# First feed-forward: the low part of a bias row on a second partition of the high part's tile, and one product over both rows

## The chip, the cores and the metric

The program runs on one core of a Trainium2 chip. Its engines work side by side and are tied together by semaphores: PE (TensorE, the products), DVE (VectorE), ACT (ScalarE), POOL (GpSimd) and SP, whose queue issues the transfers. The metric is the time of one execution on the device, in microseconds. Three runs of the kernel before took 987.18, 988.42 and 990.62 us; the median is 988.42 us.

## The reference

Four sequences of 512 tokens of 256 numbers pass through two layers, each an attention and a feed-forward, each with a layer norm, a scale, a shift and a gate. The change lies in the feed-forward of the first layer:

```python
amp = sigmoid(x @ amp_w + amp_b)
ph = tanh(x @ ph_w + ph_b) * pi
h = (cos(ph) + sin(ph)) * amp
for l in range(2):
    e = h @ ent_w[l] + ent_b[l]
    ent = e @ ent_pw[l] + ent_pb[l]
    h = layer_norm(h + ent, ln3_g[l], ln3_b[l])
    t = einsum('bsd,pdf->pbsf', h, path_w[l]) + path_b[l]
    mod = cos(phase[l]) + sin(phase[l])
    interf = sum(t * mod, axis=0)
    h = layer_norm(h + interf, ln4_g[l], ln4_b[l])
```

Each of the four layer norms is preceded by something linear in `h`, so the kernel folds all of it ahead of time into one 256x256 weight and one bias row of 256 numbers per layer norm.

## The kernel before

The feed-forward's loop is thus four **stages** (0 to 3), each "product with a 256x256 weight, plus a bias row, then normalise". A stage is done for the four sequences b = 0 to 3 in turn, and the sixteen pairs are the **units** u = 4 * stage + b. A unit has four **tiles** of 128 tokens. All numbers are held as a high and a low half of 16 bits (`wst_hi`, `wst_lo` for the weight, `fT_hi`, `fT_lo` for the turned input, `hT_hi`, `hT_lo` in stage 0).

- **PE** (lines 1664 to 1694): for every tile six products (two halves of the contraction, three pairs of high and low), and then two more that add the bias row: `ones16` (one partition, 128 ones) with `brow_hi`, and with `brow_lo`, both on partition 0. All eight go into half a PSUM bank. Unit u of stages 1 to 3 waits until the transposed input of unit u - 4 has landed (`s_fT[b]`).
- **DVE** (`statistics`, `low`, `gated`): after a unit's tiles it takes their statistics and the variance (L1830 to L1837), then, for the unit before, the low half of the normalised numbers (`xn_lo`, L1844). In the last stage `gated` multiplies by the gate and adds to the residual `x` (L1852, L1857) in place of that.
- **POOL** raises the variance to the power -1/2 (L1467), **ACT** writes the high half (`xn_hi`, L1570).
- **SP** (`turn`, L1423) issues for each unit one transpose of `xn_hi` and one of `xn_lo`, in that order. Between unit 3 and unit 4 it also issues the loads of the next layer's weights (L1429 to L1431).

The bias rows themselves are made earlier. For each of the four, PE makes a row in PSUM (`stage_row`), ACT centres it and writes `brow_hi` (L1519), and DVE writes the rest of it to `brow_lo` (L1762). Rows 0 and 1 are made while PE still does the products `z(2)` and `z(3)`; rows 2 and 3 are the last thing before stage 0. The order on each engine is the order of the code; nothing reorders it.

After the four stages DVE runs straight into the next layer's layer norm (L278), and PE next transposes what that gives (L334) and projects it with `wq1` (L99).

Of the kernel before, what the change touches and what calls it, by code (L numbers as in the profile page):

```python
# [19 lines left out]
F16 = mybir.dt.float16  # L20
I32 = mybir.dt.int32
ALU = mybir.AluOpType
ACT = mybir.ActivationFunctionType
# [3 lines left out]
P = 128  # L27
B, S, D = 4, 512, 256
# [14 lines left out]
WS = 16.0  # L43
# [59 lines left out]
def build(nc, A):  # L103
    k = Kit(nc)
# [5 lines left out]
    def place(name, shape, dt, at=None):  # L110
        n = 1
        for d in shape[1:]:
            n *= d
        n *= 2 if dt == F16 else 4
        if at is None:
            at = cur[0]
            cur[0] = (at + n + 31) & ~31
        assert at + n <= nc.sbuf_usable_end, (name, at + n)
        t = k.at(name, shape, dt, at)
        return t, at, at + ((n + 31) & ~31)  # L120

    def new(name, shape, dt):
        return place(name, shape, dt)[0]
# [10 lines left out]
    cols = new("cols", [P, NCOL], F32)  # L134
    modT = new("modT", [P, 2, 12, B], F32)
    ident = new("ident", [P, P], F32)
    ones16 = new("ones16", [1, P], F16)
    mhalf = new("mhalf", [P, NT], F32)
    stats = new("stats", [P, NT, 6], F32)
    mean = new("mean", [P, NT], F32)  # L140
# [18 lines left out]
    def layout(start):  # L159

        p = [start]

        def f(name, shape, dt):
            t, _, p[0] = place(name, shape, dt, p[0])
            return t
        f.pos = p
        return f
# [75 lines left out]
    def load_gate(sp, layer, which, sem):  # L243

        r0 = (layer * 2 + which) * B * KT
        src = gate_rows[r0:r0 + B * KT, :].rearrange("r d -> (r d)")
        return sp.dma_start(gate[:], bass.AP(tensor=src.tensor, offset=src.offset, ap=[[0, P], [1, B * D]])
                            ).then_inc(sem, 16)
# [390 lines left out]
    with nc.Block() as block:  # L639
        @block.sync  # L640
        def _(sp):
# [22 lines left out]
                         ).then_inc(s_lut, 16)  # L664

            def step(n, r, last, **_):
                if last:
                    return
# [51 lines left out]
        def _(g):  # L720
# [29 lines left out]
            alibi_of(0, 0)  # L750

            def step(n, r, b, next_of, boundary, bias, last, **_):
                if next_of is not None:
                    if not (n == 0):
# [503 lines left out]
    for sem in started:  # L1258
# [10 lines left out]
    wrow = b2a("wrow", [1, D], F32)  # L1269
# [9 lines left out]
    b2 = layout(WO)  # L1279
    wst_hi = b2("wst_hi", [P, 4, KT, D], F16)  # L1280
    wst_lo = b2("wst_lo", [P, 4, KT, D], F16)
    brow_hi = b2("brow_hi", [1, 4, D], F16)
    brow_lo = b2("brow_lo", [1, 4, D], F16)
    AFTER = b2.pos[0]
    gg = b2("gg", [P, B, D], F32)
# [35 lines left out]
                           "stage_w_lo", "bias_row_psum", "bias_row_copied", "bias_row_mean", "bias_row_centred",  # L1321
                           "bias_row_hi", "bias_row_lo", "ln_gains"))
    s_hlo1 = k.sem("sine_lo1")
    (s_wrap, s_sin, s_gg, s_xb, s_h, s_hhi, s_hlo, s_mm, s_st, s_ve, s_rs, s_xh, s_xl, s_xm, s_xb2) = (
        k.sem(n) for n in ("wrapped", "sine", "gate_ln4", "x_bias", "sine_times", "sine_hi", "sine_lo", "stage_mm",
                           "stage_stats", "stage_vareps", "stage_rstd", "stage_xn_hi", "stage_xn_lo", "stage_gated",
# [5 lines left out]
    def stage_of(u):  # L1332
        return u // B, u % B

    def stage_bank(b, t):
        return bank[2 * b + t // 2][:, (t % 2) * D:(t % 2 + 1) * D]
# [10 lines left out]
    def weight_done(i):  # L1347
        return KT * (W_ORDER.index(i) + 1)

    def w_bank(i):  # L1350
        return bank[4 + i // 2]
# [54 lines left out]
    with nc.Block() as block:  # L1406
        @block.sync
        def _(sp):
            sp.dma_start(brows[0:LE * PWN, :], A["rows"][:, R_PATHB * D:R_PHASE * D].rearrange(
                "o (r d) -> (o r) d", d=D)).then_inc(s_brows, 16)  # L1410
            sp.dma_start(brows[LE * PWN:, :], A["rows"][:, R_ENTPB * D:R_PATHB * D].rearrange(
                "o (r d) -> (o r) d", d=D)).then_inc(s_brows, 16)
            sp.wait_ge(s_browm, 1)
            sp.dma_start(browm[0:LE * PWN, :], sine_rows).then_inc(s_brows, 16)
            load_gate(sp, 0, 1, s_gate2)
            sp.dma_start(entwT[1][:], A["entwT"][:, 1]).then_inc(s_ent[1], 16)
            sp.dma_start(entpw[1][:], A["entpw"][:, 1]).then_inc(s_ent[1], 16)

            def turn(u):
                st, b = stage_of(u)  # L1420
                for src, dst, sem in ((xn_hi, fT_hi, s_xh), (xn_lo, fT_lo, s_xl)):
                    sp.wait_ge(sem, TB * u + TB)
                    sp.dma_start_transpose(dst[:, b, :, :, :].rearrange("p t c q -> p (t c) q"),  # L1423
                                           src[u % 2][:].rearrange("p t d -> p (t d)")).then_inc(s_fT[b], 16)
            sp.wait_ge(s_rlo, 4)
            sp.wait_ge(s_wlo2, 4 * KT)
            for u in range(B):
                turn(u)
            sp.dma_start(wq1[:], A["wqkv1"]).then_inc(s_wq1, 16)  # L1429
            sp.dma_start(wo1[:], A["wout1"]).then_inc(s_wq1, 16)  # L1430
            sp.dma_start(boutb[:], bass.AP(tensor=A["rows"].tensor, offset=R_BOUT * D, ap=[[0, P], [1, D]])  # L1431
                         ).then_inc(s_bout, 16)
            for u in range(B, 3 * B):
                turn(u)
            sp.wait_ge(s_xb, NT)
            load_gate(sp, 1, 0, s_gate3)
            sp.wait_ge(s_gate3, 16)
            sp.wait_ge(s_bout, 16)
# [42 lines left out]
        def _(act):  # L1481
# [28 lines left out]
            def bias_row(i):  # L1510
                ps = w_bank(i)[0:1, 0:D]
                act.wait_ge(s_rmm, i + 1)
                if i:
                    act.wait_ge(s_rlo, i)
                act.activation(wrow[:], ps, ACT.Copy, accum_out=rsum[:, i:i + 1]).then_inc(s_rf, 1)
                act.wait_ge(s_rmean, i + 1)
                act.activation(wrow[:], wrow[:], ACT.Identity, bias=rmean[:, i:i + 1]).then_inc(s_rc, 1)
                act.wait_ge(s_rc, i + 1)
                act.activation(brow_hi[:, i, :], wrow[:], ACT.Copy, scale=WS).then_inc(s_rhi, 1)  # L1519

            def sine(b):
                act.wait_ge(s_wrap, 2 * b + 2)
# [18 lines left out]
            weight_hi(0)  # L1541
            z_act(2)
            bias_row(0)
            bias_row(1)
            act.preload_act_table(ACT.Sin)
            sine(0)
# [9 lines left out]
            weight_hi(2)  # L1556
            sine(3)
            bias_row(2)
            bias_row(3)
            sine_hi(3)  # L1560

            for u in range(3 * B):
                st, b = stage_of(u)
# [4 lines left out]
                for t in range(TB):  # L1568
                    i = b * TB + t
# [26 lines left out]
        def _(pe):  # L1596
# [66 lines left out]
            for u in range(NU):  # L1663
                st, b = stage_of(u)
                if st == 0:
                    pe.wait_ge(s_hlo, b + 1)
                    pe.wait_ge(s_hlo1, b + 1)
                    if b == 0:
                        pe.wait_ge(s_wlo2, weight_done(0))
                        pe.wait_ge(s_rlo, 1)  # L1670
                        pe.wait_ge(s_act2, 4 * LASTB)
                    if b == 1:
                        pe.wait_ge(s_act2, 4 * B)
                    if b == 2:
                        pe.wait_ge(s_rf, 4)
                else:
                    pe.wait_ge(s_fT[b], 32 * st)
                    if b == 0:
                        pe.wait_ge(s_wlo2, weight_done(2))
                        pe.wait_ge(s_rlo, st + 1)  # L1680
                for t in range(TB):
                    tok = b * S + t * P
                    terms = []
                    for c in range(KT):
                        if st == 0:
                            hh, hl = hT_hi[:, c, tok:tok + P], hT_lo[:, c, tok:tok + P]
                        else:
                            hh, hl = fT_hi[:, b, t, c, :], fT_lo[:, b, t, c, :]
                        wh, wl = wst_hi[:, st, c, :], wst_lo[:, st, c, :]
                        terms += [(hh, wh), (hh, wl), (hl, wh)]  # L1690
                    terms += [(ones16[:, :], br[:, st, :]) for br in (brow_hi, brow_lo)]
                    for i, (a, w) in enumerate(terms):
                        ins = pe.matmul(stage_bank(b, t), a, w, start=(i == 0), stop=(i == len(terms) - 1))
                    ins.then_inc(s_mm, 1)
# [26 lines left out]
        def _(v):  # L1721
# [13 lines left out]
            for t in range(TB):  # L1735
                i = LASTB * TB + t
# [22 lines left out]

            def row_lo(i):  # L1760
                v.wait_ge(s_rhi, i + 1)
                v.scalar_tensor_tensor(brow_lo[:, i, :], wrow[:], WS, brow_hi[:, i, :], ALU.mult, ALU.subtract  # L1762
                                       ).then_inc(s_rlo, 1)
            def wrap(b):

# [37 lines left out]
            wrap(2)  # L1803
            row_mean(0)
            row_lo(0)
            row_mean(1)
            row_lo(1)
            sine_times(0)
            sine_times(1)
# [6 lines left out]
            weight_lo(2)  # L1816
            row_mean(2)
            row_lo(2)
            row_mean(3)
            row_lo(3)  # L1820
# [465 lines left out]
```

## Time and profile before

| what | value |
|---|---|
| median of three runs | 988.42 us (987.18 to 990.62) |
| the profiled execution's own time | 989.59 us |
| its span, first to last instruction | 987.8 us |
| mean granted TensorE clock | 0.962 |
| PE busy | 908.5 us, 92% |
| DVE busy | 751.4 us, 76% |
| the four stages on PE | 675.5 to 744.7 us of the span |

The profile is one execution. Its own time is 1.8 us longer than its span. A timeline row gives the start of a group of instructions, how long it was busy, the engine, the source line, the operation and the tiles it writes and reads; in square brackets stands how long the engine had been idle before it, and what ended that idle time. The start of one product less the start of the one before tells what it costs PE in a stream; the duration of a single product (0.27 us) is longer than that step, because products overlap.

### The profile page before, as it was taken

To read this page: it belongs to the slowest core of one execution; us is meant where nothing else is said; L and a number is where in the kernel's file an instruction comes from. 1 tells how busy PE (TensorE), PEld (TensorE's weight loads), DVE (VectorE), ACT (ScalarE), POOL (GpSimd) and SP (SyncE) were. 2 spreads that over 40 slices of the span, in tenths; PEclk is the share of its full clock that TensorE was granted. 3 is DMA by queue.
4 is the path that set the end of the run, shared out by engine and by line. 5 is a ranking of instruction groups with operands and counts; after the bars stand their busy time and mean duration, and the time that the engine had idled before them with its cause. 6 is when DMAs were issued, how large, how long until landed. Compare 5 with 4: busy or idle time off the path is not lost. (4 is left out here: it accounts for less than half of the span.)

```text
span 987.8 us, 17126 instructions
## 1 busy us (share of the span) xinstructions
PE 908.5 (92%) x5529; PEld 531.3 (54%) x5529; DVE 751.4 (76%) x1799; ACT 596.6 (60%) x1396; POOL 649.8 (66%) x818
## 2 busy tenths in 40 slices
PE   6998999999999999999999985979994979968998
PEld 4654556656555655555555552544552545534555
DVE  6778998898898889888888897654789745584322
ACT  4788778768868777787676882473331444424231
POOL 2668899989999999998898892213524423555321
PEclk9899999999999999999999996989996898989999
DMA  9455556534443334544354462201860000000001
GB/s 340 143 127 139 132 106 143 108 65 81 81 79 76 70 73 80 82 80 76 59 82 80 79 162 57 84 0 33 171 123 1 1 0 1 0 22 0 22 22 42
DMA packets 206664, 77.12 MB, mean 78 GB/s; under 512 B 198724, under 2 KB 198904, under 8 KB 205944
## 3 DMA queue, kind: packets, MB, share of 16 engines
q1 hardware_dynamic: 206584, 76.14, 35.2%
q8 instruction: 40, 0.66, 0.3%
q14 instruction: 40, 0.33, 0.1%
HBM read 25.74 MB, written 2.12 MB: 28 GB/s over the span
## 5 line engine op out<-in xcount | busy, mean ns | idle before, releaser
L767 POOL TENSOR_TENSOR parts<-prob,parts 128x512 f16<-128x512 f32 (+3 forms) x256 | 247.1, 984 | 10.5 <-ACT parts L854 0.3
L761 POOL TENSOR_SCALAR prob<-prob,sinv 128x512 f32<-128x512 f32 (+3 forms) x256 | 154.2, 602 | 65.4 <-DVE sinv L1063 45.0
L863 ACT ACTIVATE prob<-prob,smin 128x512 f32<-128x512 f32 (+3 forms) x256 | 140.5, 550 | 49.1 <-DVE smin L1044 49.0
L854 ACT ACTIVATE parts<-prob 128x512 f16<-128x512 f32 (+3 forms) x256 | 119.9, 468 | 56.3 <-POOL prob L761 49.9
L1044 DVE CUSTOM_DVE_ANT_0 prob<-bank,alibi 128x512 f32<-128x512 f32 (+3 forms) x256 | 110.9, 485 | 15.9 <-PE bank L99 10.7
L1251 PE MATMUL bank<-turned,v_hi 128*128 128x128 f16 (+3 forms) x512 | 104.4, 305 | 6.8 <-DMA turned<-parts 6.5
L99 PE MATMUL bank<-hT_hi,wqk_hi 128*128 128x512 f16 x256 | 98.1, 383 | 0.4 <-DVE hT_lo L535 0.2
L99 PE MATMUL bank<-hT_lo,wqk_hi 128*128 128x512 f16 x256 | 98.0, 383 | 0.0
L99 PE MATMUL bank<-hT_hi,wqk_lo 128*128 128x512 f16 x256 | 98.0, 383 | 0.0
L1014 DVE TENSOR_SCALAR onehot<-idx,entry,lutb 128x1072 f16<-128x1072 f16 x120 | 83.2, 734 | 0.1
L99 PE MATMUL bank<-k_hi,q_hi 128*128 128x512 f16 (+3 forms) x256 | 74.3, 303 | 6.4 <-DVE q_lo L973 6.3
L1236 PE MATMUL bank<-wo_hi,ctx_hi 128*128 128x256 f16 x256 | 70.7, 276 | 8.5 <-DVE ctx_lo L1059 5.4
L973 DVE SCALAR_TENSOR_TENSOR q_lo<-bank,bcol,q_hi 128x512 f16<-128x512 f32 x64 | 47.8, 747 | 39.9 <-ACT q_hi L831 39.5
L1251 PE MATMUL bank<-turned,v_lo 128*128 128x128 f16 (+3 forms) x256 | 78.0, 305 | 0.0
L99 PE MATMUL bank<-k_lo,q_hi 128*128 128x512 f16 (+3 forms) x256 | 77.5, 303 | 0.0
L99 PE MATMUL bank<-k_hi,q_lo 128*128 128x512 f16 (+3 forms) x256 | 74.1, 302 | 0.0
L1236 PE MATMUL bank<-wo_hi,ctx_lo 128*128 128x256 f16 x256 | 70.8, 276 | 0.0
L1236 PE MATMUL bank<-wo_lo,ctx_hi 128*128 128x256 f16 x256 | 70.7, 276 | 0.0
L747 POOL TENSOR_TENSOR alibi<-dist,slopes 128x512 f32<-128x512 f32 x64 | 66.3, 1037 | 0.1
L846 ACT ACTIVATE ctx_hi<-bank,bcol 128x512 f16<-128x512 f32 x64 | 43.4, 679 | 28.1 <-PE bank L1251 27.5
L1251 PEld LDWEIGHTS bank<-turned,v_hi 128*128 128x128 f16 x512 | 46.2, 99 | 23.3 <-DMA turned<-parts 10.5
L2105 POOL TENSOR_TENSOR mT_lo<-prod,mT_hi 128x512 f32 (+3 forms) x24 | 27.6, 1155 | 46.7 <-ACT mT_hi L2126 46.7
(302 smaller groups left out, 2401.9 us busy)
## 6 DMA issues: line engine op xcount, KB each, us to landing
stage<-in_wqk SPq DMA_DIRECT2D x8, 512.0 KB, 4.3
turned<-parts SPq DMA_TRANSPOSE x256, 2.9
idx<-in_idx SPq DMA_DIRECT2D x1, 2144.0 KB, 14.5
stage<-in_wv SPq DMA_DIRECT2D x4, 512.0 KB, 6.0
stage<-in_wo SPq DMA_DIRECT2D x4, 512.0 KB, 4.0
gate<-gate_rows SPq DMA_DIRECT2D x4, 512.0 KB, 4.2
wmod<-in_wmod SPq DMA_DIRECT2D x3, 512.0 KB, 7.7
wmod<-in_wmod SPq DMA_DIRECT2D x1, 1536.0 KB, 7.8
```

The lines of the kernel that those rows point to most:

```text
L99: ins = pe.matmul(out, a, b, start=(i == 0), stop=(i == len(terms) - 1), **kw)
L747: g.tensor_tensor(alibi[slot][:], dist[:], slopes[:, ds(head, 1)].broadcast_to([P, S]), ALU.mult).then_inc(s_alibi, 1)
L761: g.tensor_scalar(part, part, sinv[:, t:t + 1], PS, ALU.mult, ALU.mult).then_inc(s_norm, 1)
L767: g.tensor_tensor(prob_part(1, t), prob[:, SOFF[t]:SOFF[t] + (t + 1) * P], prob_part(0, t), ALU.subtract).then_inc(s_plo0, 1)
L846: act.activation(ctx_hi[:], ctx_bank[:, :], ACT.Identity, bias=bcol[:, ds(2 * H + out_h, 1)]).then_inc(s_chi, 1)
L854: act.activation(prob_part(0, t), prob[:, SOFF[t]:SOFF[t] + (t + 1) * P], ACT.Copy).then_inc(s_phi0, 1)
L863: act.activation(part, part, ACT.Exp, bias=smin[:, t:t + 1], scale=-1.0, accum_out=ssum[:, t:t + 1]).then_inc(s_exp, 1)
L973: v.scalar_tensor_tensor(q_lo[:], q_bank[:, :], bcol[:, ds(head, 1)], q_hi[:], ALU.add, ALU.subtract).then_inc(s_qlo, 1)
L1014: v.tensor_scalar(out, idx16[:, r * DCHUNK:(r + 1) * DCHUNK], entry[:, ds(m, 1)], lutb[:, 1 + part, ds(m, 1)], ALU.is_equal, ALU.mult).the ...
L1044: v.tensor_tensor_reduce(prob[:, SOFF[t]:SOFF[t] + w], score_out[t], alibi[r % 2][:, S - w:S], 1.0 / (WS * WS), 3e38, ALU.add, ALU.min, sm ...
L1236: ins = pe.matmul(oa[t // 2][:, (t % 2) * D:(t % 2 + 1) * D], ch[:, t * P:(t + 1) * P], wh[:, out_h, :], start=(out_first and t % 2 == 0 a ...
L1251: ins = pe.matmul(ctx_bank[:, j * P:512], vp[:, slot, j, col:col + HD], turned_part(part, j), start=(j == 3 and i == 0), stop=(j == 0 and ...
```

## The change

`brow` is a tile on two partitions. ACT writes the high part to partition 0, as it did. DVE still writes the low part to `brow_lo` on partition 0, since an engine works within a partition, and SP copies each low row to partition 1 of `brow` with a transfer of its own. `ones16` has two partitions of ones, and one product over two rows adds both parts. PE waits for the copies (`s_brow`), no longer for `s_rlo`.

```diff
-    ones16 = new("ones16", [1, P], F16)
+    ones16 = new("ones16", [2, P], F16)
...
-    brow_hi = b2("brow_hi", [1, 4, D], F16)
+    brow = b2("brow", [2, 4, D], F16)
     brow_lo = b2("brow_lo", [1, 4, D], F16)
...
+    s_brow = [k.sem(n) for n in ("bias_row_joined", "bias_rows_joined")]
...
-            sp.wait_ge(s_rlo, 4)
+            for i in range(4):
+                sp.wait_ge(s_rlo, i + 1)
+                sp.dma_start(brow[1:2, i, :], brow_lo[:, i, :]).then_inc(s_brow[i > 0], 16)
             sp.wait_ge(s_wlo2, 4 * KT)
...
-                act.activation(brow_hi[:, i, :], wrow[:], ACT.Copy, scale=WS).then_inc(s_rhi, 1)
+                act.activation(brow[0:1, i, :], wrow[:], ACT.Copy, scale=WS).then_inc(s_rhi, 1)
...
-                        pe.wait_ge(s_rlo, 1)
+                        pe.wait_ge(s_brow[0], 16)
...
-                        pe.wait_ge(s_rlo, st + 1)
+                        pe.wait_ge(s_brow[1], 48)
...
-                    terms += [(ones16[:, :], br[:, st, :]) for br in (brow_hi, brow_lo)]
+                    terms.append((ones16[:, :], brow[:, st, :]))
...
-                v.scalar_tensor_tensor(brow_lo[:, i, :], wrow[:], WS, brow_hi[:, i, :], ALU.mult, ALU.subtract
+                v.scalar_tensor_tensor(brow_lo[:, i, :], wrow[:], WS, brow[0:1, i, :], ALU.mult, ALU.subtract
                                        ).then_inc(s_rlo, 1)
```

In PE's order, the first tile of stage 0 before the change (`ones_55` is `ones16`):

```order
L1693 MATMUL bank<-wst_hi,hT_hi 128x256
L1693 MATMUL bank<-wst_lo,hT_hi 128x256
L1693 MATMUL bank<-wst_hi,hT_lo 128x256
L1693 MATMUL bank<-wst_hi,hT_hi 128x256
L1693 MATMUL bank<-wst_lo,hT_hi 128x256
L1693 MATMUL bank<-wst_hi,hT_lo 128x256
L1693 MATMUL bank<-brow_hi,ones_55 128x256
L1693 MATMUL bank<-brow_lo,ones_55 128x256
```

and the same tile after it:

```order
L1696 MATMUL bank<-wst_hi,hT_hi 128x256
L1696 MATMUL bank<-wst_lo,hT_hi 128x256
L1696 MATMUL bank<-wst_hi,hT_lo 128x256
L1696 MATMUL bank<-wst_hi,hT_hi 128x256
L1696 MATMUL bank<-wst_lo,hT_hi 128x256
L1696 MATMUL bank<-wst_hi,hT_lo 128x256
L1696 MATMUL bank<-brow,ones_55 128x256
```

Seven products stand where eight stood; this holds for all 64 tiles, and nothing else in PE's order differs. In SP's order, between the last load of stage weights and the first transposes, before the change:

```order
L1417 DMA entpw_10704<-in_entpw 128x2048
L1423 DMA_TRANSPOSE fT_hi<-xn_hi_10714 128x8x128 [waits stage_xn_hi,stage_w_lo,bias_row_lo]
L1423 DMA_TRANSPOSE fT_lo<-xn_lo_10716 128x8x128 [waits stage_xn_lo]
```

and after it:

```order
L1418 DMA entpw_10704<-in_entpw 128x2048
L1428 DMA brow<-brow_lo 1x16x16 [waits bias_row_lo] x4
L1424 DMA_TRANSPOSE fT_hi<-xn_hi_10714 128x8x128 [waits stage_xn_hi,stage_w_lo]
L1424 DMA_TRANSPOSE fT_lo<-xn_lo_10716 128x8x128 [waits stage_xn_lo]
```

Four small copies are new, each behind a wait for its low row; the first transpose stands behind the last of them, where it stood behind a wait for the last low row.

## Rows read from the trace of the kernel before

**Rows 1.** The profile page: busy time of the engines, and TensorE's granted clock by slice.
```profile
PE 908.5 (92%) x5529; PEld 531.3 (54%) x5529; DVE 751.4 (76%) x1799; ACT 596.6 (60%) x1396; POOL 649.8 (66%) x818
...
PEclk9899999999999999999999996989996898989999
```

**Rows 2.** Timeline, PE: start us, us, engine, line, op, out<-in, count; two tiles.
```profile
709.00 0.28 PE L1693 MATMUL bank<-wst_hi,fT_hi 128*128 128x256 f16 x1
...
709.55 0.27 PE L1693 MATMUL bank<-wst_hi,fT_lo 128*128 128x256 f16 x1
709.76 0.28 PE L1693 MATMUL bank<-brow_hi,ones 1*128 1x256 f16 x1
709.88 0.27 PE L1693 MATMUL bank<-brow_lo,ones 1*128 1x256 f16 x1
710.08 0.28 PE L1693 MATMUL bank<-wst_hi,fT_hi 128*128 128x256 f16 x1
```

**Rows 3.** Timeline, PE: first and last product of the stages, then what PE does next.
```profile
675.51 0.28 PE L1693 MATMUL bank<-wst_hi,hT_hi 128*128 128x256 f16 x1
...
744.44 0.27 PE L1693 MATMUL bank<-brow_lo,ones 1*128 1x256 f16 x1
754.39 2.21 PE L334 MATMUL bank<-ident,xq 128*128 128x128 f32 x8 [9.69 <-DVE xq L286]
```

**Rows 4.** Timeline, DVE: one whole unit between two waits, and the last stage.
```profile
731.78 0.76 DVE L1830 BATCH_NORM_STATS2 stats<-bank 128x6 f32<-128x256 f32 x2 [0.83 <-PE bank L1693]
...
732.94 1.66 DVE L1844 SCALAR_TENSOR_TENSOR xn_lo<-bank,rstd,xn_hi 128x256 f16<-128x256 f32 x4
...
736.10 0.76 DVE L1830 BATCH_NORM_STATS2 stats<-bank 128x6 f32<-128x256 f32 x2 [0.83 <-PE bank L1693]
...
744.76 1.41 DVE L1830 BATCH_NORM_STATS2 stats<-bank 128x6 f32<-128x256 f32 x4
...
749.72 1.39 DVE L278 BATCH_NORM_STATS2 stats<-x 128x6 f32<-128x256 f32 x4
```

**Rows 5.** Timeline, DMA queue of SP: a load of the next layer, transposes of unit 4.
```profile
701.34 0.58 SPq L1429 DMA_DIRECT2D wq<-in_wqkv  x1
...
702.92 1.24 SPq L1423 DMA_TRANSPOSE fT_hi<-xn_hi  x1
704.39 2.89 SPq L1423 DMA_TRANSPOSE fT_lo<-xn_lo  x1
```

**Rows 6.** Instructions of fT_lo: its twelve transposes, from issue to landing.
```profile
DMA to landing us min/median/max: 3.0/3.2/5.4
```

**Rows 7.** Timeline, ACT: the units that waited for a transpose to land.
```profile
709.83 1.57 ACT L1570 ACTIVATE xn_hi<-bank,rstd 128x256 f16<-128x256 f32 x4 [4.36 <-DMA fT_lo<-xn_lo]
...
730.50 1.57 ACT L1570 ACTIVATE xn_hi<-bank,rstd 128x256 f16<-128x256 f32 x4 [3.44 <-DMA fT_lo<-xn_lo]
```

**Rows 8.** Instructions that write brow_lo; below, time to landing of the sine rows.
```profile
L1762 DVE SCALAR_TENSOR_TENSOR brow_lo<-wrow,brow_hi x4: 412/412/414, 646.0 to 677.3; 1x256 f16<-1x256 f32 x4
...
DMA to landing us min/median/max: 3.8/3.8/3.8
```

**Rows 9.** Windows: us, busy of PE, PEld, DVE, ACT, POOL, PEclk, DMA share, GB/s.
```profile
675.50:744.70 69.20, 69.20 (x513) 39.20 (x512) 54.70 (x168) 23.39 (x57) 27.39 (x32) 1.00 0.60 117
...
746.00:748.00 2.00, 0.00 (x0) 0.00 (x0) 1.93 (x8) 0.00 (x0) 1.01 (x1) 1.00 0.00 0
748.00:750.00 2.00, 0.00 (x0) 0.00 (x0) 2.00 (x6) 0.00 (x0) 0.00 (x0) 0.66 0.01 4
```

**Rows 10.** Timeline, PE: products of 512 columns at either clock.
```profile
763.50 0.63 PE L99 MATMUL bank<-hT_lo,wq_hi 128*128 128x512 f16 x1
763.93 0.63 PE L99 MATMUL bank<-hT_hi,wq_lo 128*128 128x512 f16 x1
...
769.52 0.38 PE L99 MATMUL bank<-hT_lo,wq_hi 128*128 128x512 f16 x1
769.74 0.38 PE L99 MATMUL bank<-hT_hi,wq_lo 128*128 128x512 f16 x1
```

## The prediction

> **What bounds the kernel now.** I read the page first. PE is busy for 92% of the span at a clock that is nearly always granted in full [rows 1], but that is an average over parts with different limits, so the question is what ends last within the four stages. In the windows view of 675.5 to 744.7 us PE is busy for all of 69.20 us, DVE for 54.70, POOL for 27.39, ACT for 23.39, at a granted clock of 1.00 [rows 9]. That a busy PE is really streaming has to be read in its timeline: a tile begins at 709.00 and the next at 710.08 us, so a tile takes 1.08 us, and 64 tiles from 675.51 us [rows 3] come to 675.51 + 64 x 1.08 = 744.63 us. The last product begins at 744.44 [rows 3]. So PE is never late in these stages: no unit waited for its transposed input, and PE's stream alone sets their pace.
>
> Then DVE's timeline. In every unit it waits 0.83 us for PE before the second pair of statistics [rows 4]. The period is 736.10 - 731.78 = 4.32 us, four tiles of 1.08, so DVE has 4.32 - 0.83 = 3.49 us of work per unit. The wait at 736.10 us is its last one: it ends with unit 13. In the last stage a unit costs DVE more (the gated product and the addition to `x`), and from 736.10 on it runs through to the next layer's statistics at 749.72 us without a pause [rows 4]. PE meanwhile ends and stands idle 9.69 us until DVE has given it something to transpose [rows 3]. The end of the stages is therefore "PE's end of unit 13, plus DVE's work"; what PE saves in units 14 and 15 is worth nothing.
>
> Last the transposes. Unit 4's are slow: the load of the next layer's weights is issued at 701.34, the high transpose at 702.92, the low one at 704.39 us, and this one holds the queue 2.89 us [rows 5]. It lands 5.4 us after issue, against a median of 3.2 [rows 6], thus at 709.8 us, where ACT waited for it (709.83) [rows 7]. Unit 8, which reads it, begins at 710.08 us [rows 2]. The slack is 0.3 us.
>
> **What the change removes.** One product per tile. In the stream the steps from start to start are 0.21 us from the last full product to `brow_hi` (709.55 to 709.76), 0.12 to `brow_lo` (709.88), 0.20 to the next tile's first (710.08) [rows 2]. One of the two middle steps goes. I take it that both long steps stay, since one product of few rows still stands between full ones: 0.12 us per tile, tile 1.08 -> 0.96, unit 4.32 -> 3.84 us. The Trainium skill says in TensorEngine Tiling (Array Packing), Key Properties, that changing the tiling mode, not just the tile, drains TensorE. The trace agrees with that: steps of 0.20 and 0.21 us on either side of the rows' products against 0.11 between full ones (five steps from 709.00 to 709.55 us). By this rule two rows are still a small tile between full ones, both changes of mode stay, and the sum would be the same as by the rows; it speaks against hoping for the 0.3 us that a reader might take off from a product's own duration or from the whole group.
>
> The lone product between two long steps isn't in the trace. From below its saving could be 0 (if leaving the small mode waits for something that `brow_hi` now hides), from above 0.21 us (if the short step stays and a long one goes). The nearest row is the step itself, so 0.12 it is.
>
> Up to the end of unit 13 there are 14 units, 56 tiles: 56 x 0.12 = **6.7 us earlier**. The other eight tiles (1.0 us) are hidden under DVE, as worked out above.
>
> **What comes next when PE is faster.** DVE: 3.49 us of work in a unit of 3.84; it still waits, 0.35 us. In the last stage its chain from unit 13 on is unchanged: PE's end of unit 15 comes 7.68 us after that of unit 13, while DVE takes it up 744.76 - 736.10 = 8.66 us after [rows 4]. So DVE's chain moves as a whole.
>
> The transposes: unit 8 would be reached 32 tiles x 0.12 = 3.84 us earlier, at 706.24 us. SP's queue follows PE through DVE. Its loads and unit 4's high transpose hang on unit 4's end, 20 tiles from the start, and move by 2.4 us: the high transpose leaves at 700.5. The low one leaves when SP is free of it, 1.24 us later [rows 5] at 701.8 us. With 5.4 us to landing that is 707.2; if instead the loads in the rings set it, it lands 709.8 - 702.92 = 6.9 us after the high one leaves, 707.4. PE waits 1.0 to 1.2 us there: **1.1 us given back**. Bounds: 0 if the transposes get through faster with less behind them, and 2.4 if a delay like that of unit 9 falls on this one as well. (Unit 9's low transpose landed at 730.5 us [rows 7]; it was issued right after DVE's last low half, which by the pattern of 732.94 + 1.66 one unit later [rows 4] is at about 726.0, so it took 4.5, that is 1.3 over the median.) For unit 13, which starts at 675.51 + 52 x 1.08 = 731.67, that left 1.2 us; a unit's landing comes a fixed time after PE's end of the next unit, so the slack shrinks by two units' saving, 0.96, and 0.2 us remain. Ordinary transposes have 1.3 more. So only unit 8 waits.
>
> **What it adds.** Four copies on SP and a wait on PE. The first copy leaves when DVE's first low row ends, 646.0 + 0.4 us, the last when the fourth ends, 677.3 + 0.4 = 677.7 us [rows 8]. I take 3.8 us to landing, as for another transfer of a few rows [rows 8]: 650.2 and 681.5 us. The Trainium skill gives about 2.0 us fixed cost for one DMA, on the path issued by GpSimd (DMA: Bandwidth & Descriptors, Anatomy of one DMA); these copies go through SP's queue, so the row is used; by the page they would be there earlier still. PE needs the first at 675.51 us [rows 3], 25 us later, and the others at the start of stage 1, 675.51 + 16 x 0.96 = 690.9 us, 9 us later. On PE everything of stages 1 to 3 is queued behind that wait, and it costs nothing as long as these 9 us last. On SP the copies stand ahead of the first transpose, which waits for `xn_hi` of unit 0; DVE and ACT aren't through with that before PE's unit 0 ends at 679.4, while SP is free from about 678. Nothing moves there. The second partition of ones is written once at the start, by the same instruction.
>
> **The sum.** -6.7 + 1.1 = **-5.6 us**. On the profiled execution: 989.59 - 5.6 = 984.0 us. This execution lies 1.17 us above the median of the three runs; on the median it is 988.42 - 5.6 = **982.8 us**, which I forecast. Everything behind the stages hangs on DVE's chain and should shift as it is. A change within 0.3% (3.0 us) is about what can't be told from none here.
>
> **The rivals.**
> - *No pause at unit 8.* The load and the transposes get through a microsecond sooner. For: it is only 1.1 us of lateness. Against: the load is tied to unit 3's end, so it moves along. 988.42 - 6.7 = 981.7 us.
> - *The transposes become the bound.* Slack of 0.2 at unit 13, and a delay of 1.3 us that may fall on any transfer. If one such delay falls on unit 4's and the others cost a little, 2.4 to 2.6 us are given back: 988.42 - 6.7 + 2.6 = 984.3 us. Against: ordinary transposes keep 1.5 us of slack.
> - *The removed step isn't saved.* The long step behind the rows' product grows by what was saved, since the lone product has no other of its kind ahead of it. Tile stays 1.08: 988.4 us. For: the trace never shows a lone 16-bit product of few rows. Against: the step before `brow_hi` and that after `brow_lo` look alike, which speaks for a fixed price at each change.
> - *Slower: the clock falls within the stages.* With one product in seven at few rows and a pause at unit 8, the grant might go to half there. Price: a 512-column product steps 0.43 us at the low clock and 0.22 at the full one [rows 10], so one of 256 columns costs 0.107 us more, seven 0.75 us per tile. From 5.6 / 0.75 = 8 tiles on, all is lost; if it holds for one stage (16 tiles, 12.0 us), 994.8 us. Against: after PE's end at 744.7 us the clock still reads 1.00 up to 748 and falls only in the window after it [rows 9], so a pause of 1.1 us isn't enough by that; and the share of products with few rows goes down, from 2 in 8 to 1 in 7.
>
> **How the numbers follow.** Forecast 0.60; no pause 0.13; transposes bound 0.15; step not saved 0.08; clock 0.04. The likeliest value is 982.8. "Faster by over 0.3%" means under 985.45: all but little of the first three, 0.84. "Within 0.3%": the case of the step that isn't saved and a tail of the transposes, 0.12. Slower, 0.04. Range: from 981.7 (no pause) less 1.2 for the scatter of a median (the runs shown lie 1.2 below to 2.2 above theirs), 980.5, to 984.3 (transposes) plus 2.0, 986.3 us. Outside are the last two cases and some scatter.
>
> **What would show it.** Starts of tiles 0.96 us apart, with steps of 0.21 and 0.20 about the one row product: right; 1.08 would be the third rival. DVE's wait before the second pair of statistics 0.35 us in place of 0.83. PE idle about 1.1 us ahead of stage 2's first product, released by unit 4's low transpose, and nowhere else. The copies landing before 682 us, with no wait for them. Ahead of the next layer's first transpose PE idles 9.69 + (7.7 - 6.7) = 10.7 us. DVE reaches the next layer's statistics at 749.72 - 5.6 = 744.1 us. The prediction fails if PE waits at several units, if the granted clock leaves 1.00 between 675 and 738 us, or if the part behind 744 us changes its length by over 1 us.

## The result, and the profile after

The changed kernel took 984.53 us (median of nine runs, 980.22 to 985.72) against 989.48 us for the kernel before on the same chip (nine runs, 987.18 to 993.11). The ratio is 0.9944, with a 95% interval of 0.9926 to 0.9962: 0.38% to 0.74% faster, 3.8 to 7.3 us. Against the median of 988.42 us shown ahead, the forecast was 982.8 us (range 980.5 to 986.3).

| profiled execution, us | before | after | difference |
|---|---|---|---|
| own time | 989.59 | 980.22 | -9.4 |
| span | 987.8 | 978.4 | -9.4 |
| up to stage 0's first product | 675.51 | 673.22 | -2.3 |
| from there to the next layer's first statistics ("the stages") | 74.21 | 69.19 | -5.0 |
| from there to the end | 238.1 | 236.0 | -2.1 |

The profiled execution was the fastest of the nine. So its -9.4 us isn't the effect; the middle row is what the change does where it was made, and the other two are taken up below.

PE's timeline of the changed kernel, around the start of unit 8 (columns as in [rows 2]):

```profile
702.37 0.28 PE L1696 MATMUL bank<-wst_hi,fT_hi 128*128 128x256 f16 x1
...
702.92 0.27 PE L1696 MATMUL bank<-wst_hi,fT_lo 128*128 128x256 f16 x1
703.13 0.28 PE L1696 MATMUL bank<-brow,ones 2*128 2x256 f16 x1
703.34 0.28 PE L1696 MATMUL bank<-wst_hi,fT_hi 128*128 128x256 f16 x1
...
704.10 0.28 PE L1696 MATMUL bank<-brow,ones 2*128 2x256 f16 x1
705.37 0.28 PE L1696 MATMUL bank<-wst_hi,fT_hi 128*128 128x256 f16 x1 [0.99 <-DMA fT_lo<-xn_lo]
...
736.25 0.28 PE L1696 MATMUL bank<-brow,ones 2*128 2x256 f16 x1
747.08 2.21 PE L334 MATMUL bank<-ident,xq 128*128 128x128 f32 x8 [10.55 <-DVE xq L286]
```

The tile from 702.37 to 703.34 takes 0.97 us, where [rows 2] show 1.08. On both sides of the bias product the step is 0.21 us, as before; between the two steps only the short one of 0.12 has gone. Then PE waits 0.99 us for a transpose of unit 4, as it never did before. At the end it stands idle 10.55 us, where [rows 3] had 9.69.

DVE's timeline answers to [rows 4]:

```profile
721.02 0.76 DVE L1833 BATCH_NORM_STATS2 stats<-bank 128x6 f32<-128x256 f32 x2 [0.40 <-PE bank L1696]
...
728.80 0.76 DVE L1833 BATCH_NORM_STATS2 stats<-bank 128x6 f32<-128x256 f32 x2 [0.40 <-PE bank L1696]
...
742.41 1.40 DVE L278 BATCH_NORM_STATS2 stats<-x 128x6 f32<-128x256 f32 x4
```

Its wait per unit is 0.40 us and no longer 0.83, and from the last of these waits to the next layer's statistics it takes 742.41 - 728.80 = 13.61 us, as before (749.72 - 736.10 = 13.62). So DVE's chain moved as a whole.

SP's queue answers to [rows 5], and the instructions of the two tiles to [rows 6, 8] (for a tile: line, engine, count, shortest/median/longest ns, first and last start):

```profile
696.88 0.58 SPq L1432 DMA_DIRECT2D wq<-in_wqkv  x1
...
698.47 1.25 SPq L1424 DMA_TRANSPOSE fT_hi<-xn_hi  x1
699.76 2.98 SPq L1424 DMA_TRANSPOSE fT_lo<-xn_lo  x1
...
L1424 SPq DMA_TRANSPOSE fT_lo<-xn_lo x12: 1232/1232/2985, 684.3 to 727.8; - x12
DMA to landing us min/median/max: 3.0/3.2/5.6
...
L1428 SPq DMA_DIRECT2D brow<-brow_lo x4: 497/518/638, 644.7 to 675.4; - x4
DMA to landing us min/median/max: 1.6/1.9/2.6
```

The low transpose behind the load again holds the queue for 3 us and lands 5.6 us after issue, at 705.4, just when PE goes on. The four copies land within 2.6 us, the last by 678; PE has no wait for them.

### The profile page after: what moved, and what is told of

It is laid out like the page before. It is cut to its first block and busy times, and to the rows that moved or that the text cites. A ratio compares the mean times of both kernels' runs of the same rounds, so it can differ in the third digit from the quotient of the medians.

```text
span 978.4 us, 17002 instructions
## 1 busy us (share of the span) xinstructions
PE 893.8 (91%) x5465; PEld 527.5 (54%) x5465; DVE 751.8 (77%) x1799; ACT 596.6 (61%) x1396; POOL 650.2 (66%) x818
## 5 line engine op out<-in xcount | busy, mean ns | idle before, releaser
L767 POOL TENSOR_TENSOR parts<-prob,parts 128x512 f16<-128x512 f32 (+3 forms) x256 | 247.1, 984 | 10.5 <-ACT parts L854 0.3
```

The lines of the kernel that those rows point to most:

```text
L767: g.tensor_tensor(prob_part(1, t), prob[:, SOFF[t]:SOFF[t] + (t + 1) * P], prob_part(0, t), ALU.subtract).then_inc(s_plo0, 1)
```

## The experiments

All comparisons are with the kernel before on the same chip. "Stages" is the time from stage 0's first product to the next layer's first statistics, in the profiled execution of each kernel.

| kernel | stages, us | PE's waits in them, us | behind them, us | ratio to before (95%) | median, us |
|---|---|---|---|---|---|
| before | 74.2, again 74.2 | none | 238.1, 238.1 | 1.0013 (0.9997 to 1.0029) for the repeat | 988.8 |
| the changed kernel | 69.2, 69.2, 69.7 | 1.0, 0.9, 1.4 | 236.0, 236.25, 235.85 | 0.9944 (0.9926 to 0.9962); 0.9953 (0.9934 to 0.9971) | 984.5; 983.1 |
| before, loads early | 74.2 | none | 238.2 | 1.0002 (0.9982 to 1.0022) | 988.8 |
| changed, loads early | 68.3 | none | 237.4 | 0.9933 (0.9916 to 0.9949) | 981.3 |
| changed, every second tile turned | 67.6 | 3.2 | 238.1 | 0.9940 (0.9916 to 0.9965) | 981.9 |
| changed, 128 rows | 67.6 | 7.4 | 238.1 | 0.9944 (0.9926 to 0.9962) | 983.1 |
| before, 128 rows | 68.1 | 3.2 | 237.3 | 0.9944 (0.9925 to 0.9962) | 982.5 |
| changed, 128 rows, loads early | 63.7, again 63.6 | 4.8, 4.5 | 235.0, 235.05 | 0.9862 (0.9833 to 0.9891); 0.9882 (0.9856 to 0.9907) | 974.3; 976.3 |
| the same, three pairs of buffers | 63.6 | 4.6 | 235.3 | 0.9881 (0.9855 to 0.9908) | 976.8 |
| before, 128 rows, loads early | 64.1 | 0.6 | 238.0 | 0.9898 (0.9858 to 0.9939) | 977.5 |

The part behind the stages has the same instructions in all of these kernels, and yet its length differs by up to 3 us; "What is behind the stages" below takes this up. So a ratio isn't the gain in the stages alone.

### Is the pause at unit 8 the load's doing?

```diff
+            sp.dma_start(wq1[:], A["wqkv1"]).then_inc(s_wq1, 16)
+            sp.dma_start(wo1[:], A["wout1"]).then_inc(s_wq1, 16)
+            sp.dma_start(boutb[:], ...).then_inc(s_bout, 16)
             for u in range(B):
                 turn(u)
-            sp.dma_start(wq1[:], A["wqkv1"]).then_inc(s_wq1, 16)
-            sp.dma_start(wo1[:], A["wout1"]).then_inc(s_wq1, 16)
-            sp.dma_start(boutb[:], ...).then_inc(s_bout, 16)
```

> The changed kernel, with the three loads of the next layer's weights and bias issued ahead of unit 0's transposes, where SP idles, and no longer between units 3 and 4. 'Stages' is the time from stage 0's first product to the next layer's first statistics: 74.2 us before, 69.2 us in the changed kernel. Theory (the load delays unit 4's transposes, and that is PE's one pause, 0.99 us): no wait of PE in the stages, stages 68.2 us, 1.0 us less than the changed kernel's. Rival 1 (unit 4's transposes are late by themselves, for instance because units 0 to 3 pile up in the queue): the pause stays, stages 69.2. Rival 2 (the load, moved, delays unit 0's transposes instead): a pause of up to 1 us at unit 4, stages 69.2 or above.

PE's waits in this kernel from 670 to 750 us (engine, line, what it waited for; total us, times, longest):

```profile
PE bank L334 <- DVE xq L286: 10.6, 1, 10.6
PE bank L334 <- DVE tq L295: 0.8, 1, 0.8
PE bank L1647 <- ACT wrow L1518: 0.6, 1, 0.6
```

No wait for a transpose is left, and the stages took 68.3 us, 0.9 less. The load goes out at 676.67 and the first transpose at 683.66 us, so there was room. Both rivals fall. The whole kernel shows nothing of it: the part behind the stages is 1.4 us longer than in the changed kernel's first profile, and the ratio of 0.9933 can't be told from 0.9944. The same move in the kernel before:

> The kernel before, with the same three loads moved in the same way. Theory (before, PE's stream set the pace and unit 8 had 0.3 us of slack, so the load cost nothing): stages 74.2 us, time as before within 0.3%. Rival (the load slows the engines as such, over SBUF): stages shorter by some tenths to 1 us here too.

Stages 74.2 us, ratio 1.0002: nothing. The load has a price only since PE is faster, as the slack of 0.3 us in [rows 2, 7] said.

### Where do the two long steps come from?

```diff
-    ones16 = new("ones16", [2, P], F16)
+    ones16 = new("ones16", [P, P], F16)
-    brow = b2("brow", [2, 4, D], F16)
+    brow = b2("brow", [P, 4, D], F16)
+            g.memset(brow[:], 0.0).then_inc(s_bzero, 1)
+                    act.wait_ge(s_bzero, 1)
```

> The changed kernel, with the bias tile and the ones on 128 partitions (rows 2 to 127 of the bias tile are zeroed once), so that the bias product has the same form as the six others. Theory (the two long steps of 0.21 us about the bias product come from the change between products of 128 rows and products of few rows): steps of 0.11 us throughout, tile 7 x 0.11 = 0.77 us, PE's unit 3.1 us, below DVE's work of 3.49 per unit, so DVE sets the pace: 14 units x (4.32 - 3.49) = 11.6 us less than before, with some 2 us given back at unit 8, stages about 64.7 us. Rival 1 (the long steps come from the accumulation group's start and stop, or from reading the small tiles): tile stays 0.97 us, stages 69.2. Rival 2 (no slack in the transposes): PE waits at most units, stages 66 to 68.

PE's timeline of that kernel, and its waits for transposes (below):

```profile
678.89 0.27 PE L1700 MATMUL bank<-wst_hi,hT_lo 128*128 128x256 f16 x1
679.00 0.27 PE L1700 MATMUL bank<-brow,ones 128*128 128x256 f16 x1
679.11 0.27 PE L1700 MATMUL bank<-wst_hi,hT_hi 128*128 128x256 f16 x1
...
679.76 0.27 PE L1700 MATMUL bank<-brow,ones 128*128 128x256 f16 x1
...
PE bank L1700 <- DMA fT_lo<-xn_lo: 7.4, 5, 3.4
```

The product over 128 rows, 126 of them zeros, adds 0.11 us to its tile, which takes 0.76 us (679.00 to 679.76); six products alone would be 0.65. With two rows the tile took 0.97, so there the same sum of numbers added 0.32 us. The steps are those of the change from 128 rows to few and back. Rival 1's figure (0.97) falls; whether the small tile itself or the change beside it makes the long steps, the experiment after the next tells. But the stages took 67.6 us, not 64.7: PE waited five times, 7.4 us in all. Rival 2 had the length right ("66 to 68"), though PE waited at five of twelve units and not at most of them; I had counted 2 us for the load and nothing for the others.

There is a second loss in the same profile. Behind the wait of 3.4 us at unit 8 PE's steps are twice as long for a while, and the granted clock reads 0.50 there (two rows of the timeline, then windows, columns as in [rows 9]):

```profile
710.43 0.28 PE L1700 MATMUL bank<-wst_hi,fT_hi 128*128 128x256 f16 x1 [3.44 <-DMA fT_lo<-xn_lo]
...
711.56 0.42 PE L1700 MATMUL bank<-brow,ones 128*128 128x256 f16 x1
711.77 0.42 PE L1700 MATMUL bank<-wst_hi,fT_hi 128*128 128x256 f16 x1
...
709.00:710.00 1.00, 0.00 (x0) 0.00 (x0) 0.12 (x1) 0.00 (x0) 0.80 (x1) 1.00 1.14 136
...
712.00:713.00 1.00, 1.00 (x6) 0.74 (x5) 1.00 (x3) 0.55 (x3) 0.00 (x0) 0.50 0.00 0
```

The same happens behind the wait of 2.05 us at unit 4 (0.50 from 694 to 696 us). It holds in every profile with such a wait: all seven waits of 2.0 us or more (this kernel twice; once each the kernel with every second tile turned, the kernel before with full rows, both profiles with full rows and early loads, and that with three pairs of buffers) are followed by some 3 us at 0.50; none of the waits of up to 1.4 us is. Much of the gain on PE is kept back by the transposes and by this. The time of the whole kernel (0.9944) can't be told from the changed one's, also because the part behind the stages took 238.1 us here and 236.0 there.

> The kernel before (two bias products, no copies), with both bias tiles and the ones on 128 partitions, zeroed beyond row 0. Theory: eight products of one form, tile 8 x 0.11 = 0.88 us, PE's unit 3.5 us, as much as DVE's work of 3.49; stages about 64.7 us, as with one product over full rows, since DVE and the transposes set the pace in both. Rival (the number of products is what counts): stages at 74.2 or above 69.2 us, longer than the changed kernel's.

The same edit made to the kernel before (both bias tiles on 128 partitions, two products). Its timeline:

```profile
680.39 0.27 PE L1698 MATMUL bank<-wst_hi,hT_lo 128*128 128x256 f16 x1
680.50 0.27 PE L1698 MATMUL bank<-brow_hi,ones 128*128 128x256 f16 x1
680.61 0.27 PE L1698 MATMUL bank<-brow_lo,ones 128*128 128x256 f16 x1
680.72 0.27 PE L1698 MATMUL bank<-wst_hi,hT_hi 128*128 128x256 f16 x1
...
681.59 0.27 PE L1698 MATMUL bank<-wst_hi,hT_hi 128*128 128x256 f16 x1
```

Eight products in 0.87 us (680.72 to 681.59), less than seven take with a bias product of two rows (0.97). The stages took 68.1 us, not the 64.7 I expected, for the same reasons as above (three waits, 3.2 us, one of them 2.1 us and followed by the lower clock), but near the 67.6 with one product. The rival falls: this kernel still does all that the change took away, its stages are 1.1 us shorter than the changed kernel's, and its ratio is the same, 0.9944.

A second cut at the same question leaves the two rows and alters only what stands beside them:

```diff
-                    terms.append((ones16[:, :], brow[:, st, :]))
+                    terms.insert(0 if t % 2 else len(terms), (ones16[:, :], brow[:, st, :]))
```

> The changed kernel, but in every second tile the two-row bias product stands first in its group and not last, so that the bias products of two tiles stand side by side and PE changes between products of 128 rows and of two rows once a tile and no longer twice. Theory (each change costs 0.1 us): two tiles take 2 x 0.97 - 0.2 = 1.74 us, a unit 3.5 us, as much as DVE's work; stages 67.6 to 68.3 us, as with full rows, with PE waiting for transposes at several units. Rival (the long step comes from the two-row product as such, whatever stands beside it): tile 0.97, stages 69.2 us.

```profile
680.75 0.27 PE L1696 MATMUL bank<-wst_hi,hT_lo 128*128 128x256 f16 x1
680.95 0.39 PE L1696 MATMUL bank<-brow,ones 2*128 2x256 f16 x2
681.27 0.28 PE L1696 MATMUL bank<-wst_hi,hT_hi 128*128 128x256 f16 x1
...
682.69 0.39 PE L1696 MATMUL bank<-brow,ones 2*128 2x256 f16 x2
```

In this view of PE the two bias products stand in one row ("x2"). From pair to pair it is 682.69 - 680.95 = 1.74 us for two tiles, to the hundredth what was expected. A pair costs 0.20 + 0.32 = 0.52 us (from 680.75 to 680.95, and on to 681.27) and has one long step on either side: two long steps for two tiles, where the changed kernel has four. So the long step comes from the change beside the small product, not from the small product as such. The rule of the Trainium skill that the prediction named (TensorEngine Tiling (Array Packing), Key Properties: changing the tiling mode drains TensorE) agrees with both runs, at 0.1 us for each change of kind; that products of one or two rows run in another tiling mode, the profile doesn't show. The stages took 67.6 us, as expected, with two waits (0.4 and 2.8 us) and not several.

### What bounds the stages once PE has room?

> Bias product over 128 rows (126 of them zero), and the next layer's loads issued ahead of unit 0's transposes. With full rows alone the stages took 67.6 us, with PE waiting five times for transposes, 7.4 us in all and 3.4 at most. Theory (the longest of these waits is the load's, the others are the transposes' own time at DVE's pace): the 3.4 us wait goes, most others stay, stages 65 us (64 to 66), PE waiting 3 to 5 us. Rival (the waits are all the load's aftermath, since a late unit makes the next ones late): PE waits under 1 us, stages 62.6 us, DVE's work alone.

128 rows and the early loads together: 63.7 us. The wait of 3.4 us at unit 8 went and that of 2.0 us at unit 4 stayed; the total fell from 7.4 to 4.8, but the stages lost 3.9 us and came 0.3 below the 64 that I had given as the least. With the long wait one of the two stretches at 0.50 of the clock went as well, which I hadn't counted. The rival fell too: the waits didn't go under 1 us, and yet the stages were only 1.1 us above DVE's work alone (62.6). Why waits of 4.8 us should cost 1.1, the kernel with two products shows:

> The kernel before with full bias tiles (two products of 128 rows, no copies) and the next layer's loads ahead of unit 0's transposes. Theory (once all products have one form, DVE and the transposes set the pace, and the second bias product costs nothing that shows): stages 64.0 us (63.7 to 64.4), within 0.3% of the kernel with one full-row product and early loads. Rival (64 products more on PE, 64 x 0.11 = 7 us, are on the path at least in part): stages 66 us or more.

Here PE waits for transposes only 0.6 us and the stages take 64.1 us. The waits of PE for transposes and of DVE for PE in the stages:

```profile
PE bank L1698 <- DMA fT_lo<-xn_lo: 0.6, 2, 0.3
DVE stats L1835 <- PE bank L1698: 0.6, 3, 0.2
```

with two full bias products, and with one:

```profile
PE bank L1700 <- DMA fT_lo<-xn_lo: 4.8, 5, 2.0
DVE stats L1837 <- PE bank L1700: 0.9, 1, 0.9
```

In both kernels DVE waits for PE less than 1 us in all, so DVE sets the pace. A PE that is faster than DVE waits more and ends at the same place: the second product, 64 x 0.11 = 7 us of PE's time, moved the stages by 0.4 us. So with full rows, what the change removes is worth next to nothing in the stages. For the whole kernel it is open: the ratios, 0.9862 (0.9882 in a repeat) and 0.9898, have overlapping intervals, but the part behind the stages took 235.0 us with one product, twice, and 238.0 with two.

> The same, with a third pair of buffers for the normalised halves that are transposed, so that ACT and DVE no longer wait for the transposes of two units ago but of three. Theory (at DVE's pace the two buffers are what ties units together): ACT has no waits for transposes, DVE runs nearly without pause, stages 63 us (62.5 to 64). Rival (the chain from a unit's products over statistics, normalising and transposes to its next stage is too long for a cycle of four units): PE still waits 3 us or more for transposes, stages 65 us, as without the third pair.

A third pair of `xn_hi` and `xn_lo`, placed on `tanh`, which is dead by then. ACT's waits for transposes, 18.9 us with two pairs, are gone from the view, and nothing came of it: 63.6 us, as with two pairs (63.7 and 63.6), and PE still waits 4.6 us. My theory falls and the rival stands, in that the buffers were not the tie. That 63.6 lies in the theory's range of 62.5 to 64 is no support for it: both theory and rival were set against the 65 us then expected of the kernel with two pairs.

> One bias product over 128 rows and the loads issued early, once more and with more rounds: stages 63.7 us, 1.2 to 1.5% less than before in all.

63.6 us and 0.9882 (0.9856 to 0.9907), 1.2% less than before: it repeats. At 0.9 to 1.7% less over both rounds of measuring, this version beats both kernels. Of its 12 to 14 us, 10.5 are in the stages and 3 behind them.

### What is behind the stages, and ahead of them

> The changed kernel itself, once more, beside the others on one chip. Theory (the gain lies in the stages and is fixed by the order of the code; what lies ahead and behind varies with the granted clock from execution to execution): stages 69.2 us again with one pause of 1.0 us ahead of stage 2, time before the stages anywhere in 673 to 678 us, after them 236 to 238 us. Rival (the change also shortens what is behind the stages, 236.0 us in its first profile against 238.1 of before): 236.0 again, within 0.2.

Stages 69.2 us, one wait of 0.9 us, and 236.25 us behind them. The rival's number, just outside its 0.2. I then ran the kernel before:

> The kernel before itself, once more. Theory (behind the stages the times follow the granted clock, and this differs from execution to execution): stages 74.2 us again, the part behind them anywhere from 236 to 238.2 us, in step with the time that the clock is at its lower level. Rival (each kernel has its own value there, 238.1 us for this one): 238.1 within 0.2.

238.12 us, 0.04 from the first. The rival again.

> The changed kernel a third time, for its profile. The part behind the stages took 235.99 and 236.25 us in its first two profiles, and 238.08 and 238.12 us in the two of the kernel before. Theory 1 (the clock's course behind the stages hangs on what PE did up to there, so each kernel has its own value): 236.0 to 236.3 us again, with the clock full 36 to 40 us behind the next layer's first statistics. Theory 2 (chance, two coins each): with the clock low there, 237.3 to 238.2 us.

Stages 69.7 us, since one more wait of 0.2 us came up, and 235.85 us behind them, a little under the 236.0 to 236.3 of theory 1 and far from theory 2. Windows of 20 us that begin 30 us after the next layer's first statistics (columns as in [rows 9]), kernel before, twice:

```profile
779.72:799.72 20.00, 17.64 (x103) 10.41 (x101) 14.71 (x26) 9.25 (x15) 5.61 (x5) 0.91 0.00 1
```

```profile
780.28:800.28 20.00, 17.64 (x103) 10.39 (x101) 14.72 (x26) 9.24 (x15) 5.62 (x5) 0.91 0.00 1
```

and the changed kernel, the first and the third profile:

```profile
772.41:792.41 20.00, 17.64 (x111) 10.86 (x110) 15.11 (x25) 10.30 (x16) 4.67 (x5) 1.00 0.00 0
```

```profile
777.35:797.35 20.00, 17.65 (x112) 10.84 (x110) 15.17 (x24) 10.12 (x16) 4.50 (x4) 1.00 0.00 0
```

The granted clock is 0.91 in the one and 1.00 in the other, each time, and PE gets 111 or 112 products done where it got 103. The two kernels have the same instructions here. So the 2 us less behind the stages come with the clock's course, and in these five profiles this course goes with the kernel. The other kernels of the table fit in. In the 10 us that begin 30 us after the next layer's first statistics the granted clock is 0.83 in eight profiles, and in these the part behind the stages takes 237.3 to 238.2 us; it is 1.00 in the six others, with 235.0 to 236.3 us. Which difference ahead decides that, the runs don't tell: the changed kernel is among the six, and with every second tile turned, or with full rows, it is among the eight.

Ahead of the stages it is otherwise. The first small transfer of the feed-forward, in front of which nothing but the number of partitions of `ones16` was changed, is issued at 613.7 and 615.3 us in the two profiles of before and at 612.7, 614.2 and 615.8 us in the three of the changed kernel. From there to stage 0's first product it is 61.8 and 60.8 us before, 60.6, 61.9 and 61.8 us in the changed kernel. Neither part goes with the kernel; the first profile of the changed one was early in both, and that makes up the 2.3 us of the table.

## Why the prediction was right, point by point

- **PE's stream sets the pace up to unit 13.** Right. What was saved per tile up to there came through in the stages: 5.0, 5.0 and 4.5 us in the three profiles.
- **0.12 us per tile, both long steps stay.** Right in kind, slightly too much in size. The tile is 31.16 us / 32 = 0.974 (673.22 to 705.37 less the wait of 0.99) against 34.57 / 32 = 1.080 before, so 0.107 was saved. A step behind the lone product of 0.21 in place of 0.20 took back the rest. 56 x 0.107 = 6.0 us, where the sum had 6.7. The third rival (nothing saved) is out.
- **1.1 us given back at unit 8.** Right: 0.99, 0.9 and 1.2 us in three profiles, released by unit 4's low transpose; in the early-load kernel it went. The sum is -6.0 + 1.0 = -5.0 us, measured 5.0; the forecast of 5.6 was 0.6 too much: 0.7 by the tile's step, less 0.1 by the pause.
- **Only unit 8 waits.** Right in two profiles of three; in the third another wait of 0.2 us came up. The rival of the transposes as the bound was wrong for this kernel; in the kernel with 128 rows, whose PE is faster still, PE waited five times.
- **The clock keeps to 1.00 in the stages.** Right: it reads 1.00 in every 2 us window up to PE's last product, with pauses of 0.9 to 1.2 us. The rival of a lower clock had its price right. In the kernel with 128 rows a tile at 0.50 took 1.49 us (711.56 to 713.05) in place of 0.76, 0.73 more where the rival had 0.75. It came up there behind waits of 2.0 us and more, which this kernel doesn't have.
- **Units 14 and 15 are hidden under DVE.** Right: 13.61 us from DVE's last wait to the end, as before, and PE's idle time 10.55 us, predicted 10.7.
- **The copies cost nothing.** Right; they land in 1.9 us (median), half of the 3.8 taken.
- **Everything behind the stages keeps its length.** Wrong. By the prediction's own test, a change of over 1 us there, it failed: 1.8 to 2.3 us less in each of three profiles. The step "everything behind the stages hangs on DVE's chain and should shift as it is" took the clock's course as given. The instructions and their order are as before, but other stretches of them run at the lower clock (1.2 GHz). The range held in spite of this, since it concerns the total.
- **The total.** 5.5 us by the ratio (3.8 to 7.3), 4.6 (2.9 to 6.5) in the repeat. The two parts of the first profile come to 5.0 + 2.1 = 7.1 us. That lies inside the first interval and just outside the second, and what makes up the difference isn't settled: the part ahead spreads by more than this from one execution to the next, and only three executions have a profile. That 5.6 came so close owes something to luck, two misses of opposite sign: 0.6 us too much in the stages, and some 2 us behind them that weren't forecast.

## What to carry to other kernels

Read what a small product costs from the starts of the products around it: here it had 0.12 us of its own and 0.2 us of changes between 128 rows and few, and a tile padded with zero rows, which adds no product, got rid of the larger part. Before taking work off the engine that sets the pace, write down the slack of each thing that it never waits for; the smallest (0.3 us, behind a load for a later phase) turned into the next wait, and moving that load into an idle stretch of the queue took the wait away. When the pace has gone over to another engine, the total of the first one's waits says little: 4.8 us of them and 0.6 us ended within 0.4 us of each other. A single long wait of PE says more: read the granted clock behind it. And where the part behind an edit changes its length by 2 or 3 us with the same instructions, as here, read that part apart from the one that was edited before comparing totals.

## What the runs showed of the hardware that was not expected

- A 16-bit product of 256 columns costs 0.11 us in the stream whether its rows are numbers or zeros, and 0.32 us with the two changes of kind when it has two rows among products of 128.
- All seven waits of PE in the stages of 2.02 to 3.44 us were followed by some 3 us at a granted clock of 0.50; waits of up to 1.37 us by none.
- A transfer of 512 bytes within SBUF landed 1.6 to 2.6 us after issue.
- The course of the granted clock far behind an edit repeated with the kernel: the part behind the stages took 238.08 and 238.12 us before, with the clock at 0.91 in one stretch, 235.85 to 236.25 us with 1.00 there in all three profiles of the changed one, and 234.97 and 235.05 us in the two with 128 rows and early loads.
